# Edge features of a graph layer multiplied in 32 bits instead of as three 16-bit parts

## The chip, the cores and the metric

The kernel runs on one core of a Trainium2 chip. The metric is the device time of one execution in microseconds (us); lower is better.

## The reference

A graph network of two layers on 12500 nodes and 212500 edges with 64 features, edges sorted by their target. Cut to what matters here:

```python
h = relu(layernorm(x))                       # 12500 x 64
# first layer: neighbours' features plus the edge's own, summed per target node
agg = segment_sum(h[src] + edge_attr_64, dst)
h = relu(agg @ W1 + b1) @ W2 + b2            # then batch norm, added to x
# second layer: two graph convolutions, without edge features
out = segment_sum((x @ W)[src] * norm, dst)  # twice, then a norm over the graph, added to x
```

The sum over edges is taken three times: once with the edge features, twice without.

## The kernel before, in words

A sum over edges is a matrix product. Two ways of it work side by side. For the larger part of the edges (sorted to their target tile, the first so many groups) the kernel **builds** matrices of edge counts, 125 target nodes by all 12500 sources, and **applies** them to the node features. The remaining edges, the last ones by number, are **gathered**: GpSimd fetches the source rows by indirect transfers, ten to a group of 1280 edges, and TensorE multiplies them with a selection matrix.

- *Passes.* There are three, k = 0, 1, 2. Pass 0 runs from about 215 to 1875 us, then comes a stage of normalisation, pass 1 from 2060 to 3270, pass 2 from 3370 to the end; I call them the first, second and third. In pass 0 the kernel builds 54 tiles (32 builds each), in pass 1 it builds 17 and loads the rest as they were stored, in pass 2 it loads all. Node features are split in three parts of 16 bits (`Xp`), so that products are exact enough.
- *A build* (`bld`, L1069) multiplies two one-hot matrices of 16 bits that VectorE makes: `oh` (L939, 200 columns, one a build) and `ob` (L936, 500 columns, one for four builds). Six `oh` and three `ob` buffers; VectorE waits for a free one (semaphore `p_bld`). Two builds share a PSUM bank; ScalarE evicts each pair (L1189) into the count tile, and there are two such banks (`NBANK`), so TensorE waits for ScalarE after two pairs.
- *An application* (`app`, L1087) is four matmuls of 193 columns; 25 make a tile, which VectorE folds (L981, L982).
- *A group* (`grp`) takes 1280 edges. VectorE makes a selection matrix `S` (L949, 960 elements a lane, 16 bits), ten tiles of 128 edges by 96 targets. In pass 0 every one of the 167 groups has edge features, and 79 of them gathered rows too; in the others 54 groups have gathered rows alone. Edge features come by SyncE (L1284) into one of two buffers of 32 bits; VectorE then makes two further parts, `rest1` and `rest2` (L965, each the value less its upper 16 bits), and TensorE multiplies the upper halves of the three parts, 3 x 65 columns, in ten matmuls (L1102). Column 65 is constant one and counts the edges. For a group with gathered rows ten more matmuls (L1109, 192 columns) follow into the same PSUM columns. VectorE folds the three parts (`fold_q`, L972), TensorE turns the result (L1170) and VectorE adds it to the sum (L1000).
- *Gathers* (L1250) go into four slots; GpSimd starts the ten transfers of a group when the group four gathers earlier is done (`p_q`).
- *A node's work* of pass 0 (`hid`, `up`: L1122, L1125) and of the others (L1052) are 32-bit products of 500 and 64 columns.

`make_plan` writes for each engine one list of work with due times and sorts it; the engine works through its list in that order, so an instruction that waits holds up everything behind it on its engine. In pass 0 of VectorE's list a group has the entries `S`, `rest1`, `rest2`, `fold_q` and `add`, between the one-hots. `slow_pass`, `slow_group` and `slow_begin` belong to a repair that runs only on odd inputs, not here.

## Time and profile before

| | |
|---|---|
| three runs | 4467.49, 4489.11, 4498.46 us (median 4489.11) |
| the profiled execution | 4481.11 us, its span 4479.8 us |
| TensorE matmul / weight load | 3017 us (67%) / 2759 us (62%) |
| VectorE | 1934 us (43%) |
| GpSimd | 1876 us (42%) |
| ScalarE | 786 us (18%) |
| mean clock granted to TensorE | 0.81 |

The profile is of one execution. Busy time is the union of the engine's instructions; matmul ends are modelled, so four matmuls in a row, busy 0.51 us together, show about 250 ns each. The granted clock is a share of 2.4 GHz: 0.5 is 1.2 GHz.

### The profile page before, as it was taken

Reading aid. Unit: us, or ns where it says so; the run is one execution under the profiler, and the core shown is the slowest. Engines: PE = TensorE matmul, PEld = TensorE weight load, DVE = VectorE, ACT = ScalarE, POOL = GpSimd, SP = SyncE. Lnnn points to the kernel's source line nnn. Section 1 sums busy time; section 2 is a strip of 40 time slices with the busy share of each in tenths; the row PEclk is TensorE's granted clock in tenths of the full one; section 3 lists DMA queues with packets and bytes.
Section 4 is the critical chain, followed back from the end, with each engine's and each line's share of the span. In section 5 each row is a group of like instructions: output and inputs, shape, how many; then the busy total and the mean of one; then the engine's idle time right before and its main releaser. Section 6 shows DMA issues by size and latency. Waiting matters only on the chain.

```text
span 4479.8 us, 66587 instructions
## 1 busy us (share of the span) xinstructions
PE 3017.4 (67%) x26545; PEld 2759.1 (62%) x26545; DVE 1934.1 (43%) x4852; ACT 786.2 (18%) x1706; POOL 1875.9 (42%) x1897
## 2 busy tenths in 40 slices
PE   1266676766667667737777777777846777777777
PEld 0266566656556556627666776666846666666667
DVE  7476677777767768633232332323301111111112
ACT  5122222223222223332111111111100000000000
POOL 4554445555544442043334433344134444444441
PEclk9987888888878888758777778777968788877788
DMA  4243333344434333443333333333453333333334
GB/s 118 59 121 96 102 109 113 101 115 112 107 96 114 107 106 103 114 122 121 111 107 106 129 98 129 98 116 120 143 122 114 125 111 127 113 115 121 111 123 128
DMA packets 359880, 504.29 MB, mean 113 GB/s; under 512 B 302487, under 2 KB 302680, under 8 KB 334737
## 3 DMA queue, kind: packets, MB, share of 16 engines
q1 hardware_dynamic: 298437, 402.60, 27.6%
q0 software_dynamic: 60512, 94.12, 9.7%
q8 instruction: 219, 3.59, 0.3%
q10 hardware_dynamic: 616, 3.20, 0.3%
q14 instruction: 96, 0.78, 0.1%
HBM read 362.65 MB, written 137.13 MB: 112 GB/s over the span
## 4 chain that ended last, share of the span: by engine, by line
PE 50%; another core or an unknown queue 17%; DVE 14%; issue 13%; ACT 2%; DVEq 1%; POOL 1%; DMA 1%; SPq 0%; ACTq 0%; POOLq 0%
PE psum L1087 34%; PE psum L1069 6%; DVE arena L939 4%; PE psum L1109 3%; PE psum L1102 3%; DVE arena L965 2%; DVE arena L936 2%; DVEq L998 1%; DVE arena L949 1%; PE psum L1052 1%; ACT arena L1189 1%; PE psum L1122 1%; PE psum L1174 1%; PE psum L1170 1%
## 5 line engine op out<-in xcount | busy, mean ns | idle before, releaser
L1250 POOL DMA_INDIRECT arena<-table,srcT x1840 | 1803.2, 980 | 2238.8 <-PE psum L1109 1603.5
L1087 PE MATMUL psum<-arena 125*125 125x193 bf16 (+1 forms) x19200 | 2381.0, 274 | 407.4 <-issue 360.5
L1087 PEld LDWEIGHTS psum<-arena 125*125 125x125 fp8e4 x19200 | 2110.4, 157 | 510.1 <-issue 471.3
L1069 PE MATMUL psum<-arena 128*125 128x200 f16 x2272 | 609.2, 286 | 569.6 <-issue 244.9
L939 DVE TENSOR_SCALAR arena<-iota,keyT,oddT 128x200 f16<-128x200 f16 x2272 | 703.6, 339 | 586.1 <-remote 357.8
L1189 ACT CAST arena<-psum 125x400 uint16<-125x400 f32 x1136 | 549.7, 492 | 2131.7 <-PE psum L1069 1208.6
L1069 PEld LDWEIGHTS psum<-arena 128*125 128x125 f16 x2272 | 343.6, 157 | 664.7 <-DVE arena L939 357.2
L936 DVE TENSOR_TENSOR arena<-modT,psum 128x500 f16<-128x500 f16 x568 | 376.2, 662 | 0.1
L949 DVE SCALAR_TENSOR_TENSOR arena<-relT,psum 128x960 bf16<-128x960 f16 x272 | 310.6, 1142 | 0.0
L982 DVE TENSOR_REDUCE arena<-psum 125x64 f32<-125x192 f32 x192 | 67.1, 350 | 560.5 <-PE psum L1087 285.7
L965 DVE TENSOR_TENSOR arena<-arena 128x650 f32<-128x650 f32 (+1 forms) x334 | 274.4, 822 | 2.9 <-DMA arena<-in_edge_attr_dram 2.6
L972 DVE TENSOR_REDUCE arena<-psum 96x65 f32<-96x195 f32 (+1 forms) x275 | 96.5, 351 | 282.3 <-PE psum L1109 280.2
L1232 ACT ACTIVATE cneg<-cst 125x1 f32<-125x1 f32 x25 | 5.1, 203 | 1186.4 <-DVE arena L1024 1068.7
L1102 PE MATMUL psum<-arena 128*96 128x195 bf16 (+1 forms) x1662 | 210.4, 281 | 1.9 <-DVE arena L965 1.9
L1109 PE MATMUL psum<-arena 128*96 128x192 bf16 x1846 | 194.7, 255 | 5.4 <-DMA arena<-table,srcT 5.4
L1102 PEld LDWEIGHTS psum<-arena 128*96 128x96 bf16 (+1 forms) x1662 | 186.4, 142 | 2.4 <-issue 2.1
L1174 PE MATMUL psum<-ident,arena 125*64 125x125 f32 x192 | 60.3, 314 | 177.1 <-DVE arena L982 119.0
L981 DVE COPY cnt<-psum 125x1 f32<-125x1 f32 x123 | 19.8, 161 | 369.9 <-remote 214.6
L1109 PEld LDWEIGHTS psum<-arena 128*96 128x96 bf16 x1846 | 172.6, 129 | 6.1 <-DMA arena<-table,srcT 5.7
L1005 DVE SCALAR_TENSOR_TENSOR acc<-psum,acc 64x125 f32<-64x125 f32 x192 | 53.2, 277 | 261.2 <-remote 179.2
L1000 DVE SCALAR_TENSOR_TENSOR acc<-psum,acc 65x96 f32 (+1 forms) x275 | 68.5, 249 | 207.7 <-PE psum L1170 147.5
L1174 PEld LDWEIGHTS psum<-ident,arena 125*64 125x64 f32 x192 | 23.3, 121 | 197.9 <-issue 170.7
(207 smaller groups left out, 1006.9 us busy)
## 6 DMA issues: line engine op xcount, KB each, us to landing
arena<-counts SPq DMA_DIRECT2D x121, 1600.0 KB
counts<-arena SPq DMA_DIRECT2D x71, 1600.0 KB
arena<-in_edge_attr_dram SPq DMA_DIRECT2D x166, 320.0 KB
arena<-table,srcT POOLq DMA_INDIRECT x1840
table<-arena SPq DMA_DIRECT2D x8, 1050.0 KB
table<-arena SPq DMA_DIRECT2D x25, 168.0 KB
arena<-table SPq DMA_DIRECT2D x4, 1050.0 KB
arena<-in_x_dram ACTq DMA_DIRECT2D x4, 700.0 KB
```

Of the source, the lines that this page charges most:

```text
L936: dve.tensor_tensor(ob(four % NOB), mod, it, ALU.is_equal)
L939: dve.tensor_scalar(oh(v % NOH), iota1[:, :], keyT[:, v:v + 1], oddT[:, v:v + 1], ALU.is_equal, ALU.mult).then_inc(v_oh, 1)
L949: dve.scalar_tensor_tensor(out=S, in0=rel, scalar=0.0, in1=it, op0=ALU.add, op1=ALU.is_equal).then_inc(v_S, 1)
L965: dve.tensor_tensor(ebuf(e, i + 1)[0:parts, 0:nt * FE], a, upper, ALU.subtract).then_inc(v_rest1 if i == 0 else v_rest2, 1)
L972: dve.tensor_reduce(qbuf(n % 2)[:, 0:fe], ps_q.rearrange("p (s f) -> p f s", s=3)[:, 0:fe, :], X, ALU.add).then_inc(v_fq, 1)
L1069: pe.matmul(to, ob(v // NB4 % NOB)[:, v % NB4, :], oh(v % NOH).rearrange("p (j m) -> p j m", m=2), start=True, stop=True).then_inc(p_bld, 1)
L1087: last = pe.matmul(ps_v[n % 2][0:PN, 0:xc], A(slot)[0:PN, j, 0:PN], Xs[0:PN, j, 0:xc], start=(j == 0), stop=(j == J - 1))
L1102: last = pe.matmul(ps_q, S[0:parts, t, :], e3(v % NEDGE)[0:parts, t, :, :], start=(t == 0), stop=(t == nt - 1 and not gathered))
L1109: last = pe.matmul(to, S[0:parts, t, :], gbuf(slot)[0:parts, t, :].rearrange("p (s f) -> p s f", s=3), start=(k > 0 and t == 0), stop=(t = ...
L1174: pe.transpose(ps_g[0:F, 0:PN], vbuf(m % 2)[0:PN, :], ident[0:PN, 0:PN]).then_inc(p_win, 1)
L1189: act.copy(A2(slot)[0:PN, :, i // 2 * SUB:(i // 2 + 1) * SUB], ps_b[b // 2 % NBANK][0:PN, :].rearrange("p (j x) -> p j x", x=SUB)).then_in ...
L1250: pool.indirect_dma_start(out=gbuf(slot)[0:parts, t, :], out_offset=None, in_=tables[k], in_offset=bass.IndirectOffsetOnAxis(ap=idx, axis= ...
```

## The change

In pass 0 the edge features stay as they are, 32 bits, and are multiplied in one product of 65 columns with a selection matrix of 32 bits; L965 goes, and with it the waits between VectorE and TensorE on its parts: TensorE now waits for the transfer of the edges itself. The edge product has PSUM columns of its own (`ps_q[:, 0]`), the gathered rows the three others; `fold_q` adds four parts where a group has gathered rows, and copies one where it has none. The gathered rows still are 16 bits: they are multiplied with the upper halves of the same selection matrix (`sbuf_u`, every second 16-bit value). An edge buffer takes a third of its former room; there are now three of them, twelve `oh` instead of six and five `ob` instead of three. Passes 1 and 2 keep 16-bit selections; the larger one-hot room serves pass 1 as well. The repair code is changed to match and gets waits at its start.

```diff
--- before.py
+++ after.py
@@ -27,11 +27,11 @@
 XC = 3 * F + 2
 AP_STEP = 4
 NSLOT = 4
-NEDGE = 2
+NEDGE = 3
 NS = 2
-NOH = 6
+NOH = 12
 NB4 = 4
-NOB = 3
+NOB = 5
 NA = 4
 NBANK = 2
 TURN_GAP = 2.6
@@ -101,8 +101,6 @@
         dve.append((t - 7.0, "S", n))
         if k == 0:
             sp.append((t - 12.5, "edges", n))
-            dve.append((t - 5.2, "rest1", n))
-            dve.append((t - 4.2, "rest2", n))
         dve.append((t + 2.4, "fold_q", n))
         use.append((t + 4.6, "grp", n))
     for q in range(D):
@@ -229,7 +227,7 @@
         counts = nc.dram_tensor("counts", [D1, P, n_A], I32, kind="Internal").ap()
         o_w = o_A + NA * n_A
         o_e = o_w
-        n_e = 3 * NT * FE
+        n_e = NT * FE
         o_oh = o_e + NEDGE * n_e
         n_oh = KC // 2
         o_ob = o_oh + NOH * n_oh
@@ -238,6 +236,8 @@
         o_g = max(o_hb + 2 * JH * PN, o_e + JF)
         o_S = o_g + NSLOT * NT * 3 * F // 2
         o_v = o_S + NS * NT * W // 2
+        o_Sf = (o_g - NT * W, o_S)
+        assert NS == 2 and o_hb + 2 * JH * PN <= o_Sf[0]
         o_q = o_v + 2 * F
         AR = o_q + 2 * FE
         n_st = JH * F * 2 + JH * 3 * F // 2
@@ -305,13 +305,12 @@
         psum = ctx.enter_context(nc.psum_tensor("psum", [P, 8, 512], F32))
         ps_b = [psum[:, i, 0:2 * KC] for i in range(NBANK)]
         ps_v = [psum[:, i, 0:3 * F + 1] for i in (4, 7)]
-        ps_q = psum[0:W, 5, 0:3 * FE]
+        ps_q = psum[0:W, 5, 0:4 * FE].rearrange("p (s f) -> p s f", s=4)
         ps_g = psum[:, 6, 0:P]
         ps_i = psum[:, 2, 0:P]
         ps_t = [psum[:, i, :] for i in range(2)]
         ps_l = [psum[:, i, :] for i in (3, 0, 1)]
         ps_s = psum[:, 4, :]
-        ps_r = psum[:, 3:8, :]
 
         Xs = arena[:, 0:o_A].bitcast(BF16).rearrange("p (j x) -> p j x", x=XC)
         Xp = [Xs[:, :, i * F:(i + 1) * F] for i in range(3)]
@@ -333,18 +332,22 @@
 
             return part(o_ob, k, n_ob).bitcast(F16).rearrange("p (n d) -> p n d", d=PN)
 
-        def ebuf(k, i=0):
-            return part(o_e + k * n_e, i, NT * FE)
-
-        def e3(k):
-            upper = part(o_e, k, n_e).bitcast(BF16)[:, 1:2 * n_e:2]
-            return upper.rearrange("p (s t f) -> p t s f", s=3, t=NT)
+        def ebuf(k):
+            return part(o_e, k, n_e).rearrange("p (t f) -> p t f", f=FE)
 
         def gbuf(n):
             return part(o_g, n, NT * 3 * F // 2).bitcast(BF16).rearrange("p (t f) -> p t f", f=3 * F)
 
         def sbuf(n):
             return part(o_S, n, NT * W // 2).bitcast(BF16).rearrange("p (t w) -> p t w", w=W)
+
+        def sbuf_f(n):
+
+            return part(o_Sf[n], 0, NT * W).rearrange("p (t w) -> p t w", w=W)
+
+        def sbuf_u(n):
+
+            return part(o_Sf[n], 0, NT * W).bitcast(BF16)[:, 1:2 * NT * W:2].rearrange("p (t w) -> p t w", w=W)
 
         def node_h(i):
...
@@ -842,7 +844,8 @@
         def dve_enter(k):
             if k == 0:
                 for q in range(NEDGE):
-                    V(dve.memset(ebuf(q).rearrange("p (t f) -> p t f", f=FE)[:, :, F:FE], 1.0))
+                    V(dve.memset(ebuf(q)[:, :, F:FE], 1.0))
+                V(dve.memset(ps_q[:, 1:4, F:FE], 0.0))
                 dve.memset(Xs[0:PN, :, 3 * F:3 * F + 1], 1.0).then_inc(v_set, 1)
 
         def pe_enter(k):
@@ -942,7 +945,7 @@
                     g, n = pl["groups"][v], pl["f0"] + v
                     if n >= NS:
                         dve.wait_ge(p_q, n - NS + 1)
-                    S = sbuf(n % NS)
+                    S = sbuf_f(n % NS) if k == 0 else sbuf(n % NS)
                     if g < G:
                         rel = relT[:, :, g:g + 1].broadcast_to([P, NT, W])
                         it = ps_i[:, 0:W].rearrange("p (a w) -> p a w", a=1).broadcast_to([P, NT, W])
@@ -953,24 +956,17 @@
                         it = ps_i[0:R, 0:W].rearrange("p (a w) -> p a w", a=1).broadcast_to([R, 2, W])
                         dve.scalar_tensor_tensor(out=S[0:R, 0:2, :], in0=rel, scalar=0.0, in1=it, op0=ALU.add,
                                                  op1=ALU.is_equal).then_inc(v_S, 1)
-                elif kind in ("rest1", "rest2"):
-                    parts, nt = shape(pl["groups"][v])
-                    e, i = v % NEDGE, 0 if kind == "rest1" else 1
-                    if i == 0:
-                        dve.wait_ge(d_edg[e], (v // NEDGE + 1) * 16)
-                    else:
-                        dve.wait_ge(v_rest1, v + 1)
-                    a = ebuf(e, i)[0:parts, 0:nt * FE]
-                    upper = ebuf(e, i).bitcast(BF16)[0:parts, 1:2 * nt * FE:2]
-                    dve.tensor_tensor(ebuf(e, i + 1)[0:parts, 0:nt * FE], a, upper,
-                                      ALU.subtract).then_inc(v_rest1 if i == 0 else v_rest2, 1)
                 elif kind == "fold_q":
                     n = pl["f0"] + v
                     dve.wait_ge(p_q, n + 1)
                     if v >= 2:
                         dve.wait_ge(p_win, pl["u0"] + pl["turn"]["grp", v - 2] + 1)
-                    dve.tensor_reduce(qbuf(n % 2)[:, 0:fe], ps_q.rearrange("p (s f) -> p f s", s=3)[:, 0:fe, :],
-                                      X, ALU.add).then_inc(v_fq, 1)
+                    if v in pl["gat_of"]:
+                        parts = ps_q[:, 0 if k == 0 else 1:4, 0:fe]
+                        dve.tensor_reduce(qbuf(n % 2)[:, 0:fe], parts.rearrange("p s f -> p f s"), X,
+                                          ALU.add).then_inc(v_fq, 1)
+                    else:
+                        dve.tensor_copy(qbuf(n % 2)[:, 0:fe], ps_q[:, 0, 0:fe]).then_inc(v_fq, 1)
                 elif kind == "fold_v":
                     n = pl["d0"] + v
                     dve.wait_ge(p_app, n + 1)
@@ -1091,24 +1087,24 @@
                 elif kind == "grp":
                     g, n = pl["groups"][v], pl["f0"] + v
                     parts, nt = shape(g)
-                    S = sbuf(n % NS)
+                    S = sbuf_u(n % NS) if k == 0 else sbuf(n % NS)
                     gathered = v in pl["gat_of"]
                     pe.wait_ge(v_S, n + 1)
                     if n >= 1:
                         pe.wait_ge(v_fq, n)
                     if k == 0:
-                        pe.wait_ge(v_rest2, v + 1)
+                        pe.wait_ge(d_edg[v % NEDGE], (v // NEDGE + 1) * 16)
                         for t in range(nt):
-                            last = pe.matmul(ps_q, S[0:parts, t, :], e3(v % NEDGE)[0:parts, t, :, :],
-                                             start=(t == 0), stop=(t == nt - 1 and not gathered))
+                            last = pe.matmul(ps_q[:, 0, :], sbuf_f(n % NS)[0:parts, t, :],
+                                             ebuf(v % NEDGE)[0:parts, t, :], start=(t == 0), stop=(t == nt - 1))
                     if gathered:
                         slot = (pl["g0"] + pl["gat_of"][v]) % NSLOT
                         pe.wait_ge(d_gat[slot], gat_sum[k, v])
-                        to = ps_q.rearrange("p (s f) -> p s f", s=3)[:, :, 0:F]
+                        to = ps_q[:, 1:4, 0:F]
                         for t in range(nt):
                             last = pe.matmul(to, S[0:parts, t, :],
                                              gbuf(slot)[0:parts, t, :].rearrange("p (s f) -> p s f", s=3),
-                                             start=(k > 0 and t == 0), stop=(t == nt - 1))
+                                             start=(t == 0), stop=(t == nt - 1))
                     last.then_inc(p_q, 1)
                 elif kind == "hid":
                     u, c = pl["done"][v]
@@ -1280,7 +1276,7 @@
                     parts, nt = shape(g)
                     if v >= NEDGE:
                         sp.wait_ge(p_q, v - NEDGE + 1)
-                    to = ebuf(v % NEDGE).rearrange("p (t f) -> p t f", f=FE)
+                    to = ebuf(v % NEDGE)
                     sp.dma_start(to[0:parts, 0:nt, 0:F], edge_g[g] if g < G else edge_r).then_inc(d_edg[v % NEDGE], 16)
                 elif kind == "keep":
                     slot = (pl["s0"] + v) % NA
...
```

## Rows read from the trace of the kernel before

**Rows 1.** First and third pass, by windows: us, busy (records), clock granted.

```profile
215.00:1915.00 1700.00, 1161.01 (x9848) 1039.01 (x9846) 1226.19 (x3114) 482.24 (x1030) 753.21 (x728) 0.82 0.39 107
3370.00:4480.00 1110.00, 805.15 (x7316) 750.68 (x7316) 147.48 (x356) 27.22 (x81) 454.51 (x482) 0.80 0.37 118
```

**Rows 2.** The chain of waits, 215 to 1915 us: share by line.

```profile
by line: PE psum L1087 15.5%; another core or an unknown queue 12.8%; PE psum L1069 11.7%; issue 11.6%; DVE arena L939 9.3%; PE psum L1102 7.3%; DVE arena L965 5.9%; DVE arena L936 4.4%; PE psum L1109 3.2%; DVE arena L949 3.2%; ACT arena L1
```

**Rows 3.** Timeline of TensorE, third pass: start, us, what, count, idle before.

```profile
3506.92 3.48 PE L1087 MATMUL psum<-arena 125*125 125x192 bf16 x37
3511.46 0.49 PE L1087 MATMUL psum<-arena 125*125 125x192 bf16 x4 [1.06 <-issue]
```

**Rows 4.** Timelines of TensorE, GpSimd and ScalarE around 1045 us.

```profile
1045.34 0.25 PE L1069 MATMUL psum<-arena 128*125 128x200 f16 x1
...
1047.94 0.94 POOL L1250 DMA_INDIRECT arena<-table,srcT  x1 [0.30 <-issue]
...
1050.74 0.89 ACT L1189 CAST arena<-psum 125x400 uint16<-125x400 f32 x2 [6.00 <-remote]
```

**Rows 5.** By windows: a stretch of ten gathers, the stretch behind it.

```profile
563.00:576.00 13.00, 6.65 (x68) 6.10 (x66) 8.33 (x23) 2.83 (x6) 9.75 (x10) 0.91 0.34 72
576.00:585.30 9.30, 7.55 (x55) 7.27 (x54) 7.35 (x19) 2.36 (x5) 0.00 (x0) 0.58 0.19 42
3504.30:3516.50 12.20, 7.69 (x79) 6.93 (x78) 2.06 (x6) 0.81 (x3) 9.43 (x10) 0.97 0.46 157
3516.50:3525.60 9.10, 7.99 (x64) 7.65 (x65) 0.85 (x3) 0.00 (x0) 0.00 (x0) 0.66 0.31 90
```

**Rows 6.** Groups of instructions, 215 to 1915 us: busy, mean ns, idle before.

```profile
L1069 PE MATMUL psum<-arena 128*125 128x200 f16 x1684 | 441.9, 285 | 427.5 <-ACT arena L1189 196.1 <-issue 159.8 <-DVE arena L939 70.0
...
L965 DVE TENSOR_TENSOR arena<-arena 128x650 f32<-128x650 f32 x324 | 267.3, 825 | 2.9 <-DMA arena<-in_edge_attr_dram 2.6 <-issue 0.2
L1069 PEld LDWEIGHTS psum<-arena 128*125 128x125 f16 x1683 | 251.4, 156 | 501.0 <-DVE arena L939 304.3 <-issue 195.5
...
L949 DVE SCALAR_TENSOR_TENSOR arena<-relT,psum 128x960 bf16<-128x960 f16 x162 | 185.2, 1143 | 0.0
...
L972 DVE TENSOR_REDUCE arena<-psum 96x65 f32<-96x195 f32 x164 | 57.3, 349 | 2.2 <-PE psum L1102 2.2
```

**Rows 7.** L1052 and L1122: ns shortest/median/longest, first and last start.

```profile
L1052 PE MATMUL psum<-w,acc x200: 242/273/469, 2064.4 to 3249.8; 65*125 65x64 f32 x100
...
L1122 PE MATMUL psum<-acc,w x50: 579/683/1199, 360.2 to 1875.0; 64*128 64x500 f32 x50
```

**Rows 8.** Timeline of TensorE: products of 32 and 16 bits, next instruction.

```profile
3505.99 1.01 PE L1052 MATMUL psum<-w12b,acc 65*125 65x64 f32 x8
3506.83 0.25 PE L1170 MATMUL psum<-ident,arena 96*64 96x96 f32 x1
...
2064.42 1.83 PE L1052 MATMUL psum<-w,acc 65*125 65x64 f32 x8
2066.04 0.37 PE L1069 MATMUL psum<-arena 128*125 128x200 f16 x1
...
604.38 1.08 PE L1102 MATMUL psum<-arena 128*96 128x195 bf16 x10
605.29 0.91 PE L1109 MATMUL psum<-arena 128*96 128x192 bf16 x9
...
592.92 1.84 PE L1102 MATMUL psum<-arena 128*96 128x195 bf16 x10
594.56 0.69 PE L1087 MATMUL psum<-arena 125*125 125x193 bf16 x3
```

**Rows 9.** Groups of instructions, whole span.

```profile
L1069 PE MATMUL psum<-arena 128*125 128x200 f16 x2272 | 609.2, 286 | 569.6 <-issue 244.9 <-ACT arena L1189 234.7 <-DVE arena L939 87.3
...
L1102 PE MATMUL psum<-arena 128*96 128x195 bf16 x1660 | 210.0, 281 | 1.9 <-DVE arena L965 1.9
```

**Rows 10.** The chain of waits, 1715 to 1875 us: share by line.

```profile
by line: DVE arena L939 17.9%; PE psum L1087 10.5%; DVE arena L965 10.4%; DVE arena L936 8.4%; DVE arena L949 5.9%; PE psum L1102 5.8%; another core or an unknown queue 5.7%; issue 5.6%; PE psum L1122 4.5%; DMA arena<-in_edge_attr_dram 4.4%
```

34 lines of the change are left out of this document (16 added, 18 removed).

## The prediction, made before the changed kernel was run

> **What bounds the kernel now.** I read the busy table by stage first. The first pass (building, applying and all edge groups) takes 1700 us, and there VectorE is busy 72% and TensorE 68% [rows 1]: neither is full, so each must be waiting for the other or for a third. The third pass shows what TensorE does when nobody feeds it by hand: VectorE is busy 13% there, yet TensorE gets through only 7316 matmul records in 1110 us, 6.59 per us, against 9848 in 1700 us, 5.79 per us, in the first [rows 1]. Left alone it does over 10 per us, 37 in 3.48 us [rows 3].
>
> The chain of waits of the first pass [rows 2] is a mixture: TensorE's lines together about 38%, VectorE's about 23% (one-hots 9.3, the two subtractions of L965 5.9, their blocks 4.4, the selection 3.2), and 24% that is put down to "another core or an unknown queue" and to "issue". On one core there is no other core, so I looked at what happens in that quarter.
>
> It is the gathers. In the third pass TensorE runs those 37 matmuls without a gap early in a stretch of ten indirect transfers, and then four after 1.06 us in which it waited for nothing that the profile shows [rows 3]. In the first pass the same shows as late signals: TensorE's one-hot matmul is recorded at 1045.34, ScalarE, idle for 6.00 us, is released only at 1050.74, behind the last gather, which GpSimd issued at 1047.94 [rows 4]. Counted by windows, a stretch of ten gathers holds 68 records in the first pass and 79 in the third; the stretch behind it 55 and 64, and the clock granted there is 0.58 and 0.66, more than half of it at 1.2 GHz, since TensorE stood before [rows 5]. So a stretch of gathers gives TensorE a fixed number of records, whatever they are, and what does not fit is done behind it, part of it at the low clock. The first pass lives close to that limit: 5.79 against 6.59.
>
> **The change, part by part.**
> *The subtractions go.* L965 is 324 instructions of 825 ns in the stretch, 267 us of VectorE's 1226 [rows 6]. That is not the gain: the chain holds 5.9% of 1700, 100 us, of it [rows 2]. What TensorE itself waited for VectorE's one-hots is 70 us by the matmul row and 304 us by the weight-load row, which also holds waits that ended for other reasons; the matmul row puts 196 us on ScalarE's evictions and 160 on nothing seen [rows 6]. Relief is therefore between 0 and 304; I take 70, the row of the engine that is near its limit.
> *The products in 32 bits.* Each edge tile is now one matmul of 195 columns of 16 bits; it becomes one of 65 columns of 32 bits. The trace has 32-bit products of this kind: L1052, 100 matmuls in the code of a pass (25 chunks of four) and 200 records [rows 7]. So one such matmul is two weight loads and two matmul records. Eight of them start from 3505.99 to 3506.83, 105 ns each at the high clock, and from 2064.42 to 2066.04, 203 ns each at the low one; ten tiles of L1102 take 604.38 to 605.29, 91 ns each, and 592.92 to 594.56, 164 ns each [rows 8]. L1052 loads 125 columns and streams 64, ours load 96 and stream 65; if the load sets the pace, as the longer side, a record is an estimated 96/125 of that, 81 and 156 ns. A tile then goes from 91 to 162 ns (+71) or from 164 to 312 (+148). There are 1662 tiles (166 groups of ten, 1660 of them in [rows 9], and one of two): +118 us if all run at the high clock, +246 if all at the low one; with 105 ns unscaled, +198. And 1662 records more are 1662 places more in a budget that the gathers limit by number. I take +140: nearer the warm end, since what a period gains is done at its end, when the clock is back.
> A second way to the same number: 9848 + 1662 = 11510 records at the third pass's 6.59 per us are 1746 us, 46 more than now. That is what is left if VectorE's relief is complete.
> The Trainium skill, "FP8 and Floating Point Precision", section "TensorE Precision Notes", says that true FP32 takes four passes through the array. By that alone a tile is 4 x 65 = 260 columns against 195, an estimated third more, 91 to 121 ns, +50 us where the scaled rows of L1052 give +118 at the same clock, and the whole would be 4465. The trace agrees on the work being split (two records each); its pace of 105 ns is slower than 64 columns explain by this count. A time near that is rival C below, worked out there from rows.
> *The selections in 32 bits.* L949 writes 960 elements in 1143 ns, L965 650 of 32 bits in 825 [rows 6]: both 1.2 to 1.3 ns an element, so the wider output should cost nothing; at most the load of twice the bytes, which no row shows, and which I bound at 10% of 185 us, 19 us of VectorE, covered now that it has 267 us to spare. The gathered tiles read every second 16-bit value of it; L1102 reads its moving side so already at 91 ns for 195 columns.
> *The fold.* 88 groups without a gather copy 65 columns instead of reducing 195 in 349 ns [rows 6]: saves 0 to 349 ns each, up to 31 us of VectorE; 79 with one reduce 260 instead of 195, at a third more at most 9 us. Both inside the relief.
> *Buffers.* The third edge buffer takes a wait of SyncE away that delays nothing: L965 waited 2.6 us for edge data [rows 6]. TensorE now waits for the edge transfer itself, with one-hot matmuls and ScalarE's evictions queued behind; a transfer that is late costs its lateness, at most those 2.6 us as rows stand. Twelve one-hots for six let VectorE run ahead while TensorE stands in a gather stretch, and are why I count the relief fully. In the second pass they can give what TensorE waited for one-hots outside the first, 87 less 70, 17 us [rows 6, 9]; I take 5. The waits added in the code of the repair are not run (that code is jumped over).
> In the gather-free end of the first pass, 1715 to 1875, VectorE is the bound: 10.4% of 160 us, 17 us, for L965 [rows 10]; some of it is paid back by 192 tiles at +71 ns, 14 us. It is part of the 70.
> **Sum:** +140 - 70 - 5 = +65 us on the profiled execution's 4481, 4546. That execution lies 8 us below the median of the runs, 4489, so 4555 (rounded).
>
> **Rivals.**
> *A, VectorE sets the first pass, and the change is faster.* Then the 100 us of chain come off and the added records fall into the 539 us in which TensorE is idle there [rows 1, 2]: 4389. For it: VectorE is the busier engine and full outside the gather stretches. Against: those idle times lie inside the stretches, where more records are no use, and the stretch behind them runs on the low clock already. 0.15.
> *B, slower still: the added records land where the clock is low.* Each gather stretch ends with a standing TensorE and 0.58 of the clock [rows 5]; if 20 records more per pair of groups push more of the work there, the price is the low clock's, +246, and with the relief of 70 and without the rest: 4489 + 176 = 4665. It decides once the work behind a stretch no longer ends before the next one begins. 0.13.
> *C, the 32-bit product is cheaper than L1052 tells.* If the load of 96 columns hides behind the record before and the 65 columns set the pace, L1122 bounds it: its shortest record streams 500 columns of 32 bits in 579 ns [rows 7], under 1.2 ns a column with its start and end in it; at an estimated 0.9 a record is 58 ns, a tile 116, +25 each and +42 in all. With 87 us of relief, between the 70 taken and the chain's 100: 4489 + 42 - 87 = 4444. That a product runs as one record is part of it, though L1052 speaks against that. 0.08.
> *The forecast,* a partial trade at a net loss: 4500 to 4620, 0.64.
>
> **Numbers.** A measurement of this kernel tells about 1% from no change, 45 us: the three runs of before span 31. Slower than 4534: two thirds of the forecast (0.42) and B, 0.55. Faster than 4444: A and half of C, 0.19. The rest, 0.26. The range 4430 to 4660 leaves out most of A and the upper half of B, about 0.19.
>
> **What would show it.** In the profile after: no L965; the edge matmul's line with about 3324 records and as many loads, start to start near 81 ns at the high clock; VectorE's busy time in the first pass down by about 250 us; TensorE idle before the one-hot matmul with less of it on VectorE and no less on ScalarE; a stretch of ten gathers still holding about 70 records, with more records, 75 and not 55, behind it; passes two and three unchanged within 20 us. It is wrong if a gather stretch of the first pass holds clearly more than 80 records, or if the first pass gets shorter: then the fixed number was not what held it, and A was right.

## The result, and the profile after

The changed kernel takes 4623.04 us (median of 10 runs, 4612.02 to 4636.87) where the kernel before takes 4488.25 (10 runs beside it): ratio 1.031, 95% interval 1.029 to 1.032, 135 us slower. Direction and range were as forecast; the loss is twice the 66 us forecast. The experiments show that one of its two large terms had the wrong sign, and that the size of the other depends on whether the subtractions are there. Line numbers have shifted: the one-hot matmul L1069 is L1065, the application L1087 is L1083, the edge matmul L1102 is L1098, the one-hot L939 is L942.

By windows, first and third pass of the kernel after (us, then busy time and records of TensorE, its weight loads, VectorE, ScalarE, GpSimd; clock granted, DMA share, GB/s):

```profile
215.00:2060.00 1845.00, 1381.18 (x11464) 1221.97 (x11463) 969.72 (x2785) 482.71 (x1028) 699.69 (x728) 0.79 0.39 99
...
3515.00:4623.00 1108.00, 800.79 (x7298) 742.96 (x7296) 145.74 (x352) 26.42 (x78) 455.66 (x482) 0.81 0.37 118
```

The end of the first pass is told by the last product of its nodes (ns shortest/median/longest; first and last start):

```profile
L1118 PE MATMUL psum<-acc,w x50: 579/683/1199, 385.8 to 2021.2; 64*128 64x500 f32 x50
```

It starts at 2021.2 us, before at 1875.0 [rows 7]: 146 us later, where the span is 143.5 us longer, so all of the loss lies in the first pass. It has 1616 more records than in [rows 1] and VectorE is busy 970 us for 1226; the third pass is as it was. The groups of instructions in the first pass:

```profile
L1083 PE MATMUL psum<-arena 125*125 125x193 bf16 x5381 | 826.6, 285 | 139.3 <-issue 137.0 <-ACT arena L1185 0.6
...
L942 DVE TENSOR_SCALAR arena<-iota,keyT,oddT 128x200 f16<-128x200 f16 x1677 | 479.3, 330 | 0.0
...
L1065 PE MATMUL psum<-arena 128*125 128x200 f16 x1682 | 454.4, 293 | 244.3 <-issue 128.8 <-ACT arena L1185 83.1 <-DVE arena L942 30.8
...
L1098 PE MATMUL psum<-arena 128*96 128x65 f32 x3240 | 343.4, 263 | 33.6 <-issue 33.3
```

VectorE's one-hots wait for nothing any more (its idle time now stands ahead of other entries of its list), and TensorE's idle time ahead of its one-hot matmul falls from 427 to 244 us, that put down to VectorE from 70 to 31, that to ScalarE from 196 to 83 [rows 6]. It has not gone: 137 us of "issue" stand ahead of the applications, and 33 ahead of the edge products. In a second trace of the kernel before (g1 below) the applications' group has next to none:

```profile
L1087 PE MATMUL psum<-arena 125*125 125x193 bf16 x5368 | 741.5, 274 | 1.9 <-issue 1.9
```

The chain of waits of the first pass says the same:

```profile
by line: PE psum L1083 25.6%; another core or an unknown queue 14.8%; PE psum L1098 13.4%; issue 12.7%; PE psum L1065 12.2%; PE psum L1105 3.3%; DVE arena L942 2.9%; ACT arena L1185 2.9%; PE psum L1121 1.9%; PE psum L1118 1.5%; DVE arena L9
```

VectorE's one-hots fell from 9.3% to 2.9%, its subtractions' 5.9% are gone, and the edge products went from 7.3% to 13.4%; "another core" and "issue" together hold 27.5%, before 24.4% [rows 2].

The edge products by the timeline of TensorE, twenty records (ten tiles) and the next instruction, at the high and at the low clock:

```profile
619.13 1.84 PE L1098 MATMUL psum<-arena 128*96 128x65 f32 x20
...
620.80 1.00 PE L1105 MATMUL psum<-arena 128*96 128x192 bf16 x10
...
628.61 3.12 PE L1098 MATMUL psum<-arena 128*96 128x65 f32 x20
...
631.53 0.85 PE L1083 MATMUL psum<-arena 125*125 125x193 bf16 x4
```

Ten tiles take 1.67 and 2.92 us, 167 and 292 ns each, 84 and 146 ns a record: the estimates from L1052 were 81 and 156. Against the 91 and 164 ns of [rows 8] a tile costs 76 to 128 ns more. Last, two stretches of ten gathers, each with what lies behind it:

```profile
599.10:612.30 13.20, 7.55 (x71) 6.44 (x70) 6.14 (x17) 2.29 (x5) 9.50 (x10) 0.86 0.52 96
...
612.30:622.10 9.80, 8.35 (x71) 8.05 (x70) 5.63 (x17) 2.85 (x6) 0.02 (x1) 0.67 0.01 2
...
622.10:635.50 13.40, 9.70 (x74) 8.07 (x72) 5.66 (x16) 2.46 (x5) 9.66 (x10) 0.87 0.81 208
...
635.50:646.90 11.40, 10.08 (x75) 8.10 (x76) 6.66 (x21) 4.46 (x12) 0.02 (x1) 0.70 0.14 32
```

They hold 71 and 74 records, and 71 and 75 are done behind them at a clock of 0.67 and 0.70, against 68 and 55 in [rows 5]. Over all the stretches of ten of the first pass (those with a pause behind them) the means are 68 in a stretch and 73 behind it, in the trace of before 70 and 51.

### The profile page after: what moved, and what is told of

It reads as the page before. It is cut to its first block, busy times and chain, and to the rows that moved or that the text cites. A ratio compares the mean times of both kernels' runs of the same rounds, so it can differ in the third digit from the quotient of the medians.

```text
span 4623.3 us, 69579 instructions
## 1 busy us (share of the span) xinstructions
PE 3229.9 (70%) x28207; PEld 2936.3 (64%) x28207; DVE 1668.4 (36%) x4520; ACT 787.5 (17%) x1706; POOL 1824.2 (39%) x1897
## 4 chain that ended last, share of the span: by engine, by line
PE 57%; another core or an unknown queue 17%; issue 14%; DVE 6%; ACT 2%; DVEq 1%; DMA 1%; POOL 1%; SPq 0%; ACTq 0%; POOLq 0%
PE psum L1083 38%; PE psum L1065 6%; PE psum L1098 5%; PE psum L1105 3%; DVE arena L942 2%; ACT arena L1185 1%; PE psum L1048 1%; DVEq L994 1%; DVE arena L939 1%; PE psum L1166 1%; PE psum L1121 1%; PE psum L1170 1%; PE psum L1118 1%; POOL acc L620 0%
## 5 line engine op out<-in xcount | busy, mean ns | idle before, releaser
L1083 PE MATMUL psum<-arena 125*125 125x193 bf16 (+1 forms) x19200 | 2455.7, 276 | 550.4 <-issue 500.4
L1246 POOL DMA_INDIRECT arena<-table,srcT x1840 | 1751.8, 952 | 2444.5 <-PE psum L1105 1812.9
L1083 PEld LDWEIGHTS psum<-arena 125*125 125x125 fp8e4 x19200 | 2140.9, 159 | 688.3 <-issue 646.6
L1065 PE MATMUL psum<-arena 128*125 128x200 f16 x2272 | 619.9, 292 | 388.8 <-issue 222.4
L1065 PEld LDWEIGHTS psum<-arena 128*125 128x125 f16 x2272 | 355.0, 162 | 499.8 <-issue 367.9
L942 DVE TENSOR_SCALAR arena<-iota,keyT,oddT 128x200 f16<-128x200 f16 x2272 | 657.9, 334 | 1.8 <-remote 1.0
L1098 PE MATMUL psum<-arena 128*96 128x65 f32 (+1 forms) x3324 | 355.9, 265 | 33.6 <-issue 33.3
L939 DVE TENSOR_TENSOR arena<-modT,psum 128x500 f16<-128x500 f16 x568 | 376.3, 663 | 0.2
L1098 PEld LDWEIGHTS psum<-arena 128*96 128x96 f32 (+1 forms) x3324 | 340.3, 183 | 30.5 <-issue 29.3
L952 DVE SCALAR_TENSOR_TENSOR arena<-relT,psum 128x960 f32<-128x960 f16 (+1 forms) x272 | 310.5, 1142 | 0.0
L966 DVE TENSOR_REDUCE arena<-psum 96x64 f32<-96x192 f32 (+1 forms) x187 | 71.8, 384 | 376.4 <-PE psum L1105 354.3
L969 DVE COPY arena<-psum 96x65 f32<-96x65 f32 x88 | 19.4, 220 | 421.3 <-remote 414.2
```

Source lines behind the costliest of these rows:

```text
L939: dve.tensor_tensor(ob(four % NOB), mod, it, ALU.is_equal)
L942: dve.tensor_scalar(oh(v % NOH), iota1[:, :], keyT[:, v:v + 1], oddT[:, v:v + 1], ALU.is_equal, ALU.mult).then_inc(v_oh, 1)
L952: dve.scalar_tensor_tensor(out=S, in0=rel, scalar=0.0, in1=it, op0=ALU.add, op1=ALU.is_equal).then_inc(v_S, 1)
L966: dve.tensor_reduce(qbuf(n % 2)[:, 0:fe], parts.rearrange("p s f -> p f s"), X, ALU.add).then_inc(v_fq, 1)
L1065: pe.matmul(to, ob(v // NB4 % NOB)[:, v % NB4, :], oh(v % NOH).rearrange("p (j m) -> p j m", m=2), start=True, stop=True).then_inc(p_bld, 1)
L1083: last = pe.matmul(ps_v[n % 2][0:PN, 0:xc], A(slot)[0:PN, j, 0:PN], Xs[0:PN, j, 0:xc], start=(j == 0), stop=(j == J - 1))
```

## The experiments

The runs fell on four chips, two of each of two paces. On chips 1 and 9 the kernel before takes 4482 and 4487 us, on chips 4 and 7 4380; I call the first pair A and the second B. The chip of the result is not on record; by its 4488 us it goes with A. Expectations name times as on A, most of those for runs on B too; I compare distances from the kernel before that ran beside each.

| kernel | chips | us | before | ratio [95%] | distance |
|---|---|---|---|---|---|
| after, the result | A | 4623.0 | 4488.3 | 1.031 [1.029, 1.032] | +135 |
| after again (f2) | B | 4561.3 | 4379.5 | 1.042 [1.037, 1.046] | +182 |
| before, no subtractions (h1) | A | 4566.4 | 4482.1 | 1.019 [1.017, 1.022] | +84 |
| the same (e2) | B | 4482.8 | 4379.3 | 1.023 [1.019, 1.026] | +104 |
| before, PSUM work in their place (f3) | B | 4519.8 | 4379.5 | 1.032 [1.028, 1.037] | +140 |
| after, subtractions back (e3) | B | 4514.1 | 4379.3 | 1.029 [1.024, 1.033] | +135 |
| after, subtractions unwaited (g4) | A | 4614.0 | 4486.7 | 1.028 [1.025, 1.031] | +127 |
| the same (h2) | A | 4608.1 | 4482.1 | 1.029 [1.026, 1.032] | +126 |
| after, old one-hot buffers (e4) | B | 4559.5 | 4379.3 | 1.041 [1.037, 1.045] | +180 |
| after, one 16-bit product (e5) | B | 4453.0 | 4379.3 | 1.015 [1.011, 1.020] | +74 |
| after, two 16-bit products (e6) | B | 4485.5 | 4380.8 | 1.025 [1.021, 1.030] | +105 |
| two 16-bit parts (e8b) | B | 4375.0 | 4380.8 | 0.998 [0.995, 1.000] | -6 |
| before, plain transfers (e7a) | B | 3983.7 | 4380.8 | 0.909 [0.905, 0.913] | -397 |
| after, plain transfers (e7b) | B | 3797.0 | 4380.8 | 0.867 [0.864, 0.871] | -584 |
| before, gathers spread (f4) | B | 4139.1 | 4379.5 | 0.944 [0.940, 0.948] | -240 |
| after, gathers spread (f5) | B | 4150.1 | 4379.5 | 0.948 [0.942, 0.953] | -229 |
| two parts, spread in all passes (g2) | A | 3513.8 | 4486.7 | 0.783 [0.780, 0.785] | -973 |
| after, spread in all passes (g3) | A | 3552.2 | 4486.7 | 0.792 [0.789, 0.795] | -934 |

**The subtractions alone.** The kernel before, without them; second and third part of the edge features are set to zero once:

```diff
-            dve.append((t - 5.2, "rest1", n))
-            dve.append((t - 4.2, "rest2", n))
...
-                        pe.wait_ge(v_rest2, v + 1)
+                        pe.wait_ge(d_edg[v % NEDGE], (v // NEDGE + 1) * 16)
```

> The kernel before without the two subtractions of VectorE: the second and third part of the edge features are set to zero once, TensorE waits for the transfer of the edges itself, and its matmuls and their number stay (the output lacks the two lower parts of the edge features). It prices VectorE's relief alone. Theory 1, the relief is worth next to nothing, because in the gather stretches TensorE gets through a fixed number of records whoever feeds it: 4488 us like before, within 25. Theory 2, the relief was worth the 70 us of the forecast or more and the 32-bit products cost over 200: 4420 or less. Theory 3, the price lies in the buffers or the wait for the transfer: 4420 or less here too.

> The kernel before without the two subtractions once more (second and third part of the edge features zero), since the chips differ: on the one where the kernel before takes 4380 us it was 103 us slower than that, and on the one where it takes 4488 it hasn't run. Theory 4 holds on every chip if it is slower there too; by the traces of before and after, 146 us longer in the first pass with 138 us of longer edge products, the relief there is near nothing: 4488 within 25. The forecast's relief would be 4420.

Slower, by 104 us on B and by 84 on A. No theory stated had this: taking 267 us of work [rows 6] off VectorE and adding nothing makes the kernel slower. By windows, two stretches of ten gathers of h1, and what lies behind each:

```profile
562.60:575.80 13.20, 7.59 (x66) 6.94 (x64) 5.49 (x18) 2.46 (x5) 9.47 (x10) 0.87 0.28 62
...
575.80:585.30 9.50, 7.56 (x57) 7.59 (x58) 7.23 (x19) 2.47 (x6) 0.00 (x0) 0.64 0.66 209
...
585.30:598.60 13.30, 6.25 (x63) 5.57 (x61) 5.03 (x17) 2.35 (x5) 9.47 (x10) 0.81 0.27 62
...
598.60:607.10 8.50, 6.79 (x59) 6.75 (x60) 7.28 (x19) 2.85 (x6) 0.05 (x1) 0.69 0.18 40
```

66 and 63 records in a stretch, 57 and 59 behind. So what was lost was lost inside the stretches. For what the subtractions do there I ran the kernel before again, for a trace.

> The kernel before, unchanged, for a trace on the chip of these runs. Theory 4: a transfer that meets a subtraction takes about 1350 ns here too, and a stretch of ten holds clearly more matmul records than the 63 of the kernel without subtractions. Theory 5: about as many, and TensorE's time is lost elsewhere.

Timeline of its GpSimd in one stretch (start, us; idle before):

```profile
562.61 1.57 POOL L1250 DMA_INDIRECT arena<-table,srcT  x1 [0.30 <-issue]
...
564.48 1.51 POOL L1250 DMA_INDIRECT arena<-table,srcT  x1 [0.30 <-issue]
...
566.30 0.97 POOL L1250 DMA_INDIRECT arena<-table,srcT  x1 [0.30 <-issue]
...
570.10 1.71 POOL L1250 DMA_INDIRECT arena<-table,srcT  x1 [0.30 <-issue]
...
572.12 0.95 POOL L1250 DMA_INDIRECT arena<-table,srcT  x1 [0.30 <-issue]
```

and the subtractions of VectorE at that time:

```profile
562.52 0.82 DVE L965 TENSOR_TENSOR arena<-arena 128x650 f32<-128x650 f32 x1
...
564.34 0.82 DVE L965 TENSOR_TENSOR arena<-arena 128x650 f32<-128x650 f32 x1
...
570.17 0.83 DVE L965 TENSOR_TENSOR arena<-arena 128x650 f32<-128x650 f32 x1
...
571.15 0.83 DVE L965 TENSOR_TENSOR arena<-arena 128x650 f32<-128x650 f32 x1
```

The transfers that start at 562.61, 564.48 and 570.10 meet a subtraction and take 1.57, 1.51 and 1.71 us; those between take 0.95 to 0.97. In the whole first pass of this trace 198 transfers overlap a subtraction, and 101 of them take more than 1.2 us; of the 558 others none does. Almost all of the long ones (93) are transfers where a subtraction began between 0.4 us ahead of their start and 0.2 us behind it; only 5 with such a subtraction stayed short. The group of the transfers in the first pass of this kernel, of h1, and of the kernel after with subtractions that nobody waits for:

```profile
L1250 POOL DMA_INDIRECT arena<-table,srcT x724 | 748.3, 1034 | 766.5 <-PE psum L1109 561.4 <-issue 198.8 <-remote 6.3
```

```profile
L1250 POOL DMA_INDIRECT arena<-table,srcT x724 | 686.2, 948 | 934.0 <-PE psum L1109 735.2 <-issue 198.8
```

```profile
L1261 POOL DMA_INDIRECT arena<-table,srcT x726 | 748.3, 1031 | 893.2 <-PE psum L1120 692.5 <-issue 199.3 <-remote 1.3
```

A mean of 1034 ns with subtractions, 948 without, 1031 with them put back. The 86 ns make 0.86 us for a stretch of ten, and TensorE uses it well; the stretch shown above, with its four subtractions, and a usual one, both of the kernel before:

```profile
561.40:576.60 15.20, 11.17 (x121) 10.30 (x119) 13.31 (x37) 4.74 (x10) 11.48 (x10) 1.00 0.35 79
...
599.90:613.80 13.90, 6.92 (x72) 6.34 (x71) 9.43 (x24) 3.26 (x7) 10.11 (x10) 0.86 0.37 83
```

121 records where three transfers were held up by four subtractions, 72 in a usual one. The first is an extreme: the next group follows it 1.5 us later, and the clock stays at 1.00. But the stretches that stand apart say the same. In this trace those with none, one, two and three transfers over 1.2 us (9, 31, 18 and 3 stretches) hold 64, 69, 77 and 90 records in the mean, and from the start of one to the start of the next it is 22.1, 21.6, 21.0 and 19.5 us. In h1, where no transfer of its 72 stretches is held up, it is 61 records and 22.5 us.

**Contact or time.** The kernel before with work of the same length, waited for in the same way, that stays in PSUM:

```diff
-                    dve.tensor_tensor(ebuf(e, i + 1)[0:parts, 0:nt * FE], a, upper,
-                                      ALU.subtract).then_inc(v_rest1 if i == 0 else v_rest2, 1)
+                    spare = psum[:, 2, (1 + v % 2) * P:(2 + v % 2) * P]
+                    some = ps_i[:, 0:P].rearrange("p (w a) -> p w a", a=1).broadcast_to([P, P, 5])
+                    dve.tensor_reduce(spare, some, X, ALU.add).then_inc(v_rest1 if i == 0 else v_rest2, 1)
```

> The kernel before with each subtraction replaced by an operation of VectorE of nearly its length that reads and writes PSUM only (640 values of a constant, reduced; second and third part of the edge features are zero, so the output lacks them); the entries of VectorE's list and the waits of TensorE on them are those of before. In the traces a gather transfer that meets a subtraction takes 1352 ns instead of 944. Theory 4, the subtractions hold up the gathers at the arrays' memory and TensorE gets on meanwhile, so that taking them away costs: without that contact it is as slow as without subtractions, ratio 1.022, 4475 us, gathers flat at 944 ns. Theory 5, the waits and VectorE's pace make the difference: ratio 1.00, 4380.

On B +140, slower even than without any. Its VectorE group that stands for L965, and its transfers:

```profile
L967 DVE TENSOR_REDUCE psum<-psum 128x128 f32<-128x640 f32 x326 | 267.6, 821 | 4.8 <-DMA arena<-in_edge_attr_dram 4.7
```

```profile
L1251 POOL DMA_INDIRECT arena<-table,srcT x724 | 689.2, 952 | 919.4 <-PE psum L1110 720.6 <-issue 198.8
```

VectorE is as busy as before (821 ns and 326 times), the waits are the same, the transfers are flat at 952 ns, and 140 us are gone. The work in PSUM shows no price of its own there: ScalarE's evictions from PSUM take 492 ns in the mean here, in e2 and in the kernel before. So the contact with the gathers is worth 140 us on B, and VectorE's time, with TensorE's wait on it, costs 140 - 104 = 36, give or take 25 by the two intervals. That is the forecast's relief, half its size; the other side of it was missing.

**The same in the kernel after.** Subtractions back, result unused, TensorE waiting for them (e3, and two edge buffers), or not (g4, h2); f2 is the kernel after itself.

```diff
-NEDGE = 3
+NEDGE = 2
...
+                    a = part(o_e, v % NEDGE if i == 0 else NEDGE, n_e)
+                    dve.tensor_tensor(part(o_e, NEDGE, n_e)[0:parts, 0:nt * FE], a[0:parts, 0:nt * FE],
+                                      a.bitcast(BF16)[0:parts, 1:2 * nt * FE:2],
+                                      ALU.subtract).then_inc(v_rest1 if i == 0 else v_rest2, 1)
```

> The kernel after with the two subtractions back on VectorE, their result unused, and TensorE waiting for them; two edge buffers, the room of the third holds the result. The same relief from the other side. Theory 1: 4623 us like after, 4610 to 4645. Theory 2: the relief of 70 us is lost again, 4690 or more. Theory 3, the buffers' part: the third edge buffer is gone here as well, below 4600 if that was the harm.

> The kernel after, unchanged, beside the kernel before on the chip of these runs, where the kernel before takes 4380 us and not 4488. If the change costs the same share there as in its own runs: ratio 1.031, 4515 us. A ratio of 1.04 or more would say that the subtractions put back into it gained, one of 1.02 that they cost.

> The kernel after with the two subtractions on VectorE, result unused, where TensorE does not wait for them but for the transfer of the edges, as in the kernel after; SyncE waits for them ahead of the next edge transfer into the buffer. The contact alone, without the wait. Theory 4: as fast as with the wait, ratio 1.029, 4510 us. Theory 5, the wait made the difference: 1.042, 4561 us.

> The kernel after with subtractions that TensorE does not wait for, once more: 1.028 on the chip where after was 1.031, where the difference says little. On the chip where after was 1.042 and subtractions with a wait 1.029: contact alone gives 1.029, the wait alone 1.042. On the first chip: 1.028 again.

On B the further work makes the kernel 47 us faster (+135 for +182). On A, where TensorE does not wait for it, it gains 8 and 9 us, and the intervals overlap: nothing clear of the noise. These runs differ in the chips and in the wait; contact without the wait was not run on B, nor with it on A, so which of the two makes the difference stays open. The hold-up as such is there on A too (1031 ns): in g4 stretches with none, one, two and three long transfers hold 71, 77, 82 and 94 records and follow one another at 23.6, 23.1, 22.7 and 21.2 us. The kernel after has 23.2, so a stretch without a long transfer has become slower in g4, and that takes part of the gain back; why is not shown.

The same runs price the products from the other side. With the subtractions kept, the kernel with 32-bit products is 135 us slower than the kernel before on B (e3), and 126 and 127 on A (h2, g4, there without TensorE's wait). With the subtractions gone it is less. The first pass of h1, where they are gone and the products are those of before:

```profile
215.00:2000.00 1785.00, 1186.33 (x9841) 1073.58 (x9840) 1011.87 (x2786) 481.48 (x1030) 690.43 (x727) 0.78 0.37 102
```

TensorE stands 1785 - 1186 = 599 us there. In the kernel after it is busy 195 us more and stands 1845 - 1381 = 464 us, and the pass is some 60 us longer.

**Buffers.**

```diff
-NOH = 12
+NOH = 6
...
-NOB = 5
+NOB = 3
```

> The kernel after with six one-hot buffers of 200 columns and three of 500 columns as before. Theory 1: the deeper buffers bring nothing that a fixed number of records per gather stretch lets through, 4623 us within 25. Theory 2: part of the relief comes by the buffers, 4650 or more. Theory 3, deeper buffers do harm: 4590 or less.

+180 for +182: the deeper one-hot buffers do nothing that can be measured.

**The products.** One product of 16 bits and 65 columns for a tile, or two (e6, a loop of two around it), in the kernel after:

```diff
-                            last = pe.matmul(ps_q[:, 0, :], sbuf_f(n % NS)[0:parts, t, :],
-                                             ebuf(v % NEDGE)[0:parts, t, :], start=(t == 0), stop=(t == nt - 1))
+                            last = pe.matmul(ps_q[:, 0, :], S[0:parts, t, :], e_u(v % NEDGE)[0:parts, t, :],
+                                             start=(t == 0), stop=(t == nt - 1))
```

> The kernel after with one 16-bit matmul of 65 columns for each edge tile, upper halves of selections and edge features, in place of the 32-bit one (the output lacks the lower 16 bits of the edge features). As many matmul records as before, no subtractions, deep buffers. Theory 1: the 1662 further records were the whole price, so 135 to 150 less than after, 4473 to 4490. Theory 2: they cost 200 or more and the relief is real: 4420 or less. Theory 3: over 4540, since buffers and waits are those of after.

> The kernel after with two 16-bit matmuls of 65 columns for each edge tile in place of the 32-bit one (the output has the upper halves of the edge features twice). As many matmul records as after, each shorter. It parts the number of the records from their duration. If the number sets the price, as the fixed number in a gather stretch would have it: 4623 us like after, down to 4600. If only the duration does: two narrow records are little longer than one of 195 columns, 4520 or less. Theory 1 allows both in part, since work behind the stretches goes by duration: about 4570.

+74, +105 and +182 with one, two, and the 32-bit one. A second record for each of 1662 tiles costs 31 us; that the two are 32-bit ones costs 77 more. If the number of records alone set the price, as it would with a fixed number in a stretch, e6 would stand near +182. It does not: that part of the forecast's picture is wrong. And e5, with as many records as e2, is 30 us faster than that (65 columns for 195) but still 74 slower than the kernel before, which has the subtractions.

**Two parts of 16 bits,** one subtraction, 130 columns, deep buffers:

```diff
-        n_e = 3 * NT * FE
+        n_e = 2 * NT * FE
...
-            dve.append((t - 5.2, "rest1", n))
-            dve.append((t - 4.2, "rest2", n))
+            dve.append((t - 4.7, "rest1", n))
```

> The kernel before with edge features in two 16-bit parts instead of three (the lowest 16 of 32 bits past the second part are left out, a relative 2 to the minus 16): one subtraction, matmuls of 130 columns instead of 195, as many records as before, twelve and five one-hot buffers. Theory 1: number of records unchanged and the relief worth next to nothing, so only what the narrower matmul saves behind the stretches: 4450 to 4485. Theory 2: half the relief as well, 4440 or less. Theory 3, deep buffers do harm: over 4500.

No difference. My reading is that what the narrower product saves goes with the second subtraction's hold on the gathers; that split is argued from the runs above, not measured.

**Without gather stretches.** Ten plain transfers from SyncE's queue for the ten indirect ones, in the first pass:

```diff
+                        for t in range(nt):
+                            sp.dma_start(gbuf(slot)[0:parts, t, :],
+                                         tables[0][t * P:t * P + parts, :]).then_inc(d_gat0[slot], 16)
```

> The kernel before with the ten indirect transfers of each gathered group of the first pass replaced by ten plain ones from SyncE's queue, the same number of rows from the head of the table (the output has the wrong source rows there). No gather stretch is left in the first pass, so TensorE is not held to a number of records and VectorE should set the pace. Theory 1: clearly faster than before, by 100 us or more, 4390 or less. Theory 2, gathers have no part in it: within 40 of 4488.

> The kernel after with the same replacement (the output has the wrong source rows of the first pass). What counts is its distance from the same replacement in the kernel before. Theory 1: without gather stretches the relief of VectorE comes off and pays most of the further records: at most 70 us slower than the other, or faster. Theory 2, the records cost what they cost and the relief was already in the result: 135 us slower than the other, as after was than before.

With plain transfers the last product of the nodes starts at 1433.7 us in the kernel before and at 1241.8 in the kernel after. The first pass up to there, by windows:

```profile
215.00:1434.00 1219.00, 996.42 (x9328) 894.49 (x9326) 1125.50 (x2944) 441.78 (x946) 0.00 (x0) 0.93 0.52 143
```

```profile
215.00:1242.00 1027.00, 982.66 (x10738) 927.17 (x10735) 880.11 (x2595) 436.18 (x934) 0.00 (x0) 1.00 0.66 167
```

Both far faster, and now the change gains 187 us. Without gathers VectorE is busy 1126 of 1219 us in the kernel before; in the kernel after it is busy 880 of 1027, and TensorE is the fuller one, 983 of 1027 us at a clock of 1.00. This is rival A; it was right about what stands behind the gathers, where it said 100 us.

**The gathers spread.** GpSimd starts the next transfer only when TensorE has got on by a further tenth of what lies between two gathered groups (builds in the first pass; in g2 and g3 applications in the others):

```diff
+                if i >= NSLOT and t + 1 < nt:
+                    lo, hi = (pl["pe"].index(("grp", pl["gats"][i - NSLOT + d])) for d in (0, 1))
...
+                        pool.wait_ge(p_bld if k == 0 else p_step, steps[(t + 1) * len(steps) // (nt + 1)])
```

> The kernel before, where in the first pass GpSimd starts the next of the ten transfers of a group only when TensorE has done a further tenth of the builds that lie between two gathered groups. Same work, gathers spread out. Theory 4, ten transfers close together starve TensorE and spread ones don't: faster by 100 us or more, 4280 or less. Rival, each transfer costs TensorE a fixed time wherever it falls: 4380 within 30.

> The kernel after with gathers spread in the same way. Theory 4: with TensorE no longer starved the relief of VectorE counts, so it is faster than the paced kernel before or level with it, 4280 or less, where unpaced it was 135 us slower. Rival (fixed price of a transfer): 4515 within 30.

> Edge features in two 16-bit parts and the gathers of all three passes spread: in the first by TensorE's builds, in the others by its applications of four matmuls. Theory 4: the 240 us of the first pass, and something in the two others too, whose 54 gather stretches hold up TensorE as well: 100 us each, 3950 us. Rival, only the first pass gains: 4140.

> The kernel after with the gathers of all three passes spread in the same way. Theory 4: 3960 us, level with the two parts or just behind, since the 32-bit products cost TensorE time that it now needs itself. Rival: 4150 as with the first pass alone.

f4 and f5 come out as theory 4 has it: ten transfers close together starve TensorE, spread ones don't. Spread in the first pass, the kernels before and after are level (-240 and -229, intervals that overlap). g2 and g3 gain over 400 us more than the 3950 and 3960 expected: g2, with edge features in two parts, takes 3513.8 us, 22% less than the kernel before and 24% less than the one after. Its GpSimd in the third pass:

```profile
2706.45 0.94 POOL L1254 DMA_INDIRECT arena<-table,srcT  x1 [0.30 <-issue]
...
2708.52 0.94 POOL L1254 DMA_INDIRECT arena<-table,srcT  x1 [1.13 <-PE psum L1089]
...
2712.26 0.94 POOL L1254 DMA_INDIRECT arena<-table,srcT  x1 [0.30 <-issue]
...
2713.79 0.94 POOL L1254 DMA_INDIRECT arena<-table,srcT  x1 [0.58 <-PE psum L1089]
...
2716.05 0.94 POOL L1254 DMA_INDIRECT arena<-table,srcT  x1 [1.32 <-PE psum L1089]
...
2717.30 0.94 POOL L1254 DMA_INDIRECT arena<-table,srcT  x1 [0.30 <-issue]
```

and the third pass from its first products on, then two groups of ten, by windows:

```profile
2572.00:3514.00 942.00, 744.44 (x7736) 707.19 (x7736) 150.96 (x370) 27.21 (x81) 501.51 (x532) 0.91 0.47 151
...
2704.00:2719.80 15.80, 12.91 (x129) 12.59 (x130) 2.73 (x8) 0.80 (x3) 9.38 (x10) 0.89 0.40 125
...
2719.80:2735.10 15.30, 13.66 (x150) 12.44 (x147) 2.35 (x6) 0.00 (x0) 9.43 (x11) 1.00 0.47 153
```

Pauses of 0.58 to 1.32 us where TensorE is behind, some 2 us in a group, and a group holds 129 and 150 records in 15.8 and 15.3 us; in [rows 5] 79 came in the 12.2 us of a stretch and 64 in the 9.1 behind it, 143 in 21.3 us. The kernel before has the same 7736 records in a stretch that begins 100 us ahead of that of [rows 1]:

```profile
3270.00:4480.00 1210.00, 854.26 (x7736) 793.27 (x7736) 151.99 (x370) 27.22 (x81) 501.74 (x532) 0.79 0.38 118
```

So the same work takes 942 us for 1210, 8.2 records per us for 6.4, at a granted clock of 0.91 for 0.79. The transfers of this pass are as many (532 in both) and as long; only their closeness changed.

## Why the prediction was right in sign and wrong in size

- *The relief, -70: the step that failed.* Beside the gathers at full pace, taking the subtractions away made no kernel faster. Without the subtractions the kernel before becomes 84 us slower on A (h1) and 104 on B (e2); the kernel after is 47 us slower without them than with them on B (e3, f2), and 8 and 9 on A (g4, h2), which is not clear of noise. The step counted only how TensorE waits for VectorE. On B, where both sides were measured, VectorE's time and the wait on it are worth 36 us, and the subtractions' hold on GpSimd 140 the other way. Rows for it stood in the trace of before: of 196 transfers that overlap a subtraction 98 take over 1.2 us, of 561 others none, and I didn't look at what VectorE did while the long ones ran.
- *The products, +140: near the mark, or two to three times too much, by what it is measured against.* With the subtractions kept they cost 135 us on B and some 127 on A, near the forecast. With the subtractions gone first, what is left for them is 135 - 84 = 51 us on A and 182 - 104 = 78 on B (selections and buffers included; the one-hot buffers are worth nothing, e4). The two terms don't simply add up, as the sum had them. The durations were right: two records a tile, 84 and 146 ns for the estimated 81 and 156. Where the subtractions are gone part of that time falls where TensorE stood before: from h1 to the kernel after its busy time grows by 195 us and its idle time falls by 135. That the range held the result is luck in this sense: a relief of the wrong sign (154 us off, by h1) met a price that shrinks when the subtractions go (89 off). That the two leave 65 us is no test, as the 51 are what remained of the result.
- *The signs named.* Most came true with the wrong term in the sum: VectorE down by 256 us, 68 records in a stretch, 73 behind. They could not tell a relief from a loss. One did not: the idle time of the one-hot matmul put down to ScalarE fell as well, from 196 to 83 us, and 137 of "issue" came up ahead of the applications.
- *A fixed number of records in a stretch* was too strong. It came out as said in the kernel after (68 and 73 in the mean), but h1 has 61, e6 71 with the same number of products as the kernel after, the kernel before from 64 to 90 by the number of long transfers, the spread ones 129 and 150.
- *Buffers, fold, selections in 32 bits:* about nothing, as said. Deeper one-hot buffers show none in e4, and a selection takes 1143 ns before and after; the third edge buffer and the fold were not run by themselves. The 5 us of the second pass can't be told from none.
- *Rival A* falls for this kernel, and holds as soon as the gathers leave (e7). *B*: the clock behind a stretch is 0.67 and 0.70, no lower than before. *C* falls by the records' duration.
- *The Trainium skill,* "FP8 and Floating Point Precision", section "TensorE Precision Notes", has 32-bit products in four passes, by which I worked out 121 ns a tile and +50 us. The trace shows 167, so that the price on A with the subtractions gone, 51 us, comes out near it is no confirmation: it is the price of 167 ns partly covered.
- *The gathers.* The Trainium skill, "SBUF — State Buffer", section "Who interferes with whom", says that an instruction of VectorE with two inputs in SBUF contends with one of GpSimd that reads SBUF. The traces agree: 1.51 to 1.71 us for 0.95 when a transfer meets a subtraction, and 952 ns in the mean when the work is in PSUM. The same section infers that a `tensor_tensor` leaves the writing of a transfer's descriptors alone; these were `tensor_tensor`, and the transfers were held up all the same, so here the measurement decides. Read ahead of the prediction, this rule would have pointed to the brake that the change takes off GpSimd. That the brake did good stood in the trace of before as well: its stretches with none, one, two and three long transfers (10, 28, 14 and 3) hold 64, 68, 76 and 85 records and follow one another at 22.3, 21.7, 20.9 and 20.8 us.

Open: what it is that TensorE lacks while ten transfers run close together. The rows show late signals [rows 4] and idle time with nothing behind it, and the spread kernels that pauses cure it; no run here separates the signals from the descriptors or the data.

## What to carry to other kernels

An engine's work that looks like pure cost can be the brake on a third one: before its removal is booked as relief, look at what gets faster with it, and whom that hurts. Where another engine's gathers come in bursts beside a busy TensorE, try to pace them by TensorE's own progress before tuning anything else; in this kernel that was worth 22%, and the change under study only a few per cent. A sum in the right range can hold a term of the wrong sign, so test the terms one by one, and each with the other present and absent.

## What the runs showed of the hardware

- Ten indirect transfers of 0.94 us with 0.30 us between them let TensorE do 79 records in 12.2 us [rows 5], where early in the same stretch it does 37 in 3.48 without a gap [rows 3]; with some 2 us of pauses among the ten (g2) it does 129 and 150 in 15.8 and 15.3 us.
- A subtraction in SBUF (128x650, 825 ns) can lengthen an indirect transfer that it overlaps from 0.95 to 1.5 us and more: 101 of 198 in g1, nearly all those where it began between 0.4 us ahead of the transfer's start and 0.2 us behind it. A reduction in PSUM of the same length does not (f3: 952 ns in the mean).
- A product of 32 bits with 96 columns loaded and 65 streamed is two records of 84 ns at the high clock, 146 at the low one.
